# Spectral convolution in low-rank form: spreads placed after the first and third mix pair, small stages at other slots, residual loads issued ahead of mix loads

### Which function is being tuned?

```python
xf = fftshift(fft2(x, norm='ortho'))                    # x: 8 x 256 x 128 x 128, f32
mag = abs(xf).mean(axis=1)
center = mag[:, 7 x 7 around the middle].reshape(B, 49)
params = relu(center @ w1 + b1) @ w2 + b2               # 3 numbers an image
kern = _aniso_kernels(params)                           # one 7 x 7 kernel an image
filt = conv(concat(xf.real, xf.imag), kern)             # zero-padded, the same for all channels
rr, ii = wr applied over the channels of filt's two halves
return ifft2(ifftshift(complex(rr, ii)), norm='ortho').real + x
```

### What was edited?

On TensorE `spread` moves from behind the second mix pair of a unit to behind the first, and `gamma_spread` from behind the fourth to behind the third. VectorE runs `weigh` ahead of the unit's first slot and `gamma_add` between the second and the third. The small stages get other slots. The load queue issues the residual load of a tile number ahead of its mix load. One wait, on the corner map, is added to `gamma`.

```diff
-AT_SPEC, AT_FREQ, AT_HID, AT_PAR, AT_EPS, AT_EPST, AT_TAB, AT_WKN, AT_KN, AT_KAP = 0, 1, 6, 9, 15, 16, 18, 20, 22, 24
-AT_BT = {2: 0, 4: 1, 7: 2, 10: 3}
-AT_BM = {3: 0, 5: 1, 8: 2, 11: 3}
-AT_INIT = {36: 0, 37: 1, 38: 2, 39: 3}
-AT_RAW = {12 + 7 * g: g for g in range(FG)}
-AT_TURN = {14 + 7 * g: g for g in range(FG)}
+AT_SPEC, AT_FREQ, AT_HID, AT_PAR, AT_EPS, AT_EPST, AT_TAB, AT_WKN, AT_KN, AT_KAP = 0, 1, 8, 12, 16, 18, 23, 25, 26, 30
+AT_BT = {2: 0, 4: 1, 6: 2, 10: 3}
+AT_BM = {3: 0, 5: 1, 7: 2, 11: 3}
+AT_INIT = {37: 0, 41: 1, 43: 2, 47: 3}
+AT_RAW = {14: 0, 19: 1, 27: 2, 33: 3, 39: 4, 45: 5, 52: 6, 58: 7}
+AT_TURN = {15: 0, 20: 1, 28: 2, 34: 3, 40: 4, 46: 5, 53: 6, 59: 7}
 AT_LOAD = {7 * g + 2 * i: (g, i) for g in range(FG) for i in range(4)}
-AT_ROUND = {19 + i // 2: range(i, i + 2) for i in range(0, len(TERMS), 2)}
+AT_ROUND = {25 + i // 2: range(i, i + 2) for i in range(0, len(TERMS), 2)}
 FLAT = [t for now in ROUNDS for t in now]
-AT_PAD = {41: 0, 42: 1, 46: 2, 50: 3}
-AT_GT = {43: 0, 44: 1, 48: 2, 52: 3}
+AT_PAD = {49: 0, 52: 1, 54: 2, 57: 3}
+AT_GT = {51: 0, 54: 1, 56: 2, 61: 3}
+
+AT_TOTAL, AT_MAG, AT_CENTRE, AT_RAD, AT_HALF, AT_LAM, AT_EXPO, AT_EXP, AT_NORM, AT_CMAP = 3, 5, 6, 15, 16, 18, 19, 21, 22, 24
...
-FIRST_MIX = {30: 0, 32: 1, 55: 2, 59: 3}
+FIRST_MIX = {32: 0, 40: 1, 50: 2, 58: 3}
...
+                if RS <= t + 13 < TOTAL:
+                    load_res(t + 13)
                 if t + XS < TOTAL:
                     load_mix(t + XS)
-                if RS <= t + 13 < TOTAL:
-                    load_res(t + 13)
...
                     mix(2 * u, 0)
+                if u >= 1:
+                    spread(u - 1)
                 slot(p, s)
                 if 2 * u >= EARLY:
                     mix(2 * u, 1)
-                if u >= 1:
-                    spread(u - 1)
                 slot(p, s + 1)
                 if 2 * u >= EARLY:
                     mix(2 * u + 1, 0)
+                if u >= -GLAG:
+                    gamma_spread(u)
                 slot(p, s + 2)
                 if 2 * u >= EARLY:
                     mix(2 * u + 1, 1)
-                if u >= -GLAG:
-                    gamma_spread(u)
                 slot(p, s + 3)
                 if u >= 0:
                     project(u)
...
             def gamma(k, terms):
 
                 settle()
+                dve.wait_ge(cmap_set, k + 1)
...
             for u in range(-UNITS, NB * UNITS):
                 p, s = u // UNITS, 4 * (u % UNITS)
-                slot(p, s)
                 if u >= 1:
                     weigh(u - 1)
+                slot(p, s)
                 slot(p, s + 1)
-                slot(p, s + 2)
                 if u >= -GLAG:
                     for i in range(4):
                         gamma_add(u, i)
+                slot(p, s + 2)
                 slot(p, s + 3)
```

More of the change, by code:

```diff
@@ L715, in chain @@
                     nc.scalar.activation(power[:], ps[0:32 + CENTRE_PAIRS, A, 0:C], ACT.Square).then_inc(a_read, 1)
-                if s == AT_FREQ + 2:
+                if s == AT_MAG:
                     act.wait_ge(power_set, q + 1)
@@ L719, in chain @@
                                          scale=(1.0 / (P * C)) ** 2).then_inc(mag_set, 1)
-                if s == AT_PAR + 1:
+                if s == AT_RAD:
                     act.wait_ge(rsq_set, q + 1)
                     nc.scalar.activation(pc[:, 14:15], pc[:, 13:14], ACT.Sqrt).then_inc(rad_set, 1)
-                if s == AT_PAR + 3:
+                if s == AT_LAM:
                     act.wait_ge(hsq_set, q + 1)
@@ L726, in chain @@
                     nc.scalar.activation(pc[:, 27:28], pc[:, 2:3], ACT.Exp).then_inc(lam_set, 1)
-                if s == AT_PAR + 6:
+                if s == AT_EXP:
                     act.wait_ge(expo_set, q + 1)
@@ L970, in small @@
             def small(k, s):
-                if s == AT_FREQ + 1:
+                if s == AT_TOTAL:
                     total_power(k)
-                if s == AT_FREQ + 3:
+                if s == AT_CENTRE:
                     centre(k)
@@ L978, in small @@
                     direction(k)
-                if s == AT_PAR + 2:
+                if s == AT_HALF:
                     half_angle(k)
-                if s == AT_PAR + 4:
+                if s == AT_EXPO:
                     exponents(k)
-                if s == AT_PAR + 7:
+                if s == AT_NORM:
                     normalise(k)
-                if s == AT_PAR + 8:
+                if s == AT_CMAP:
                     corner_map(k)
```

### Where does the old version spend its time?

How to read it: one execution, slowest core, us unless ns; L and a number is a source line. 1 busy time by engine, 2 the same in 40 slices (tenths; PEclk the granted TensorE clock), 3 DMA queues, 4 the chain that set the end, 5 groups by cost and what they waited for, 6 DMA issues and landing times.

```text
span 1894.1 us, 35763 instructions
## 1 busy us (share of the span) xinstructions
PE 1742.9 (92%) x14658; PEld 1213.5 (64%) x14658; DVE 1043.9 (55%) x2204; ACT 591.4 (31%) x1017; POOL 751.8 (40%) x516
## 2 busy tenths in 40 slices
PE   4778999999999999998999989999999989999996
PEld 1356666666676666675666756667667667777774
DVE  0235774458545684447744468445774469545452
ACT  1333323333243333332332333333224232332221
POOL 0002344433344343443443424443344434455455
PEclk8979999999999999999999999999999999999998
DMA  9974788888898788888798778888798766788873
GB/s 365 366 282 178 254 307 327 300 284 289 308 322 301 281 287 304 325 274 286 270 322 322 282 241 332 316 317 291 257 329 304 271 222 229 245 291 298 272 240 134
DMA packets 149400, 540.90 MB, mean 286 GB/s; under 512 B 17383, under 2 KB 17646, under 8 KB 149239
## 3 DMA queue, kind: packets, MB, share of 16 engines
q1 hardware_dynamic: 112374, 404.39, 61.4%
q0 software_dynamic: 36864, 134.23, 18.3%
HBM read 404.34 MB, written 134.22 MB: 284 GB/s over the span
## 4 chain that ended last, share of the span: by engine, by line
PE 80%; DVE 11%; issue 3%; DMA 2%; SPq 2%; ACT 1%; POOL 1%; DVEq 0%; ACTq 0%; POOLq 0%
PE ps L457 45%; PE ps L486 7%; PE ps L507 6%; PE ps L474 6%; PE ps L417 5%; DVE zs L955 4%; PE ps L556 3%; DMA xn<-in_xn 1%; SPq L343 1%; PE ps L612 1%; PE ps L444 1%; DVE pc L871 1%; DVE pc L845 1%; PE ps L621 1%; SPq L369 1%
## 5 line engine op out<-in xcount | busy, mean ns | idle before, releaser
L395 POOL TENSOR_TENSOR res<-res,zs 128x1024 f32<-128x1024 f32 x256 | 605.1, 2364 | 1053.5 <-DVE zs L955 1050.7
L457 PE MATMUL ps<-wrt_sb,xc 128*128 128x256 f32 x4096 | 998.2, 391 | 0.0
L457 PEld LDWEIGHTS ps<-wrt_sb,xc 128*128 128x128 f32 x4096 | 755.2, 192 | 224.4 <-issue 123.2
L955 DVE SCALAR_TENSOR_TENSOR zs<-zs,wt,ps 128x256 f32<-128x256 f32 x1024 | 412.5, 477 | 433.6 <-PE ps L486 433.6
L659 ACT ACTIVATE zs<-ps 128x512 f32<-128x512 f32 x512 | 305.6, 597 | 762.1 <-PE ps L457 761.5
L968 DVE TENSOR_TENSOR res<-res,ps 128x512 f32<-128x512 f32 x512 | 317.2, 681 | 254.0 <-PE ps L507 173.7
L398 POOL DMA_DIRECT2D out<-res x256 | 146.4, 572 | 80.8 <-POOL res L395 70.4
L486 PE MATMUL ps<-dsb,expand_sb 8*128 8x256 f32 x2048 | 149.6, 406 | 29.8 <-issue 27.7
L507 PEld LDWEIGHTS ps<-comb_sb,turned 32*128 32x128 f32 x4096 | 127.4, 188 | 42.0 <-issue 30.0
L507 PE MATMUL ps<-comb_sb,turned 32*128 32x128 f32 x4096 | 152.0, 285 | 0.0
L474 PE MATMUL ps<-zs,kn 128*8 128x256 f32 x2048 | 135.4, 382 | 12.6 <-ACT zs L659 12.6
(11 more groups left out here) (122 smaller groups left out, 692.6 us busy)
## 6 DMA issues: line engine op xcount, KB each, us to landing
xc<-in_xc SPq DMA_DIRECT2D x256, 512.0 KB, 4.9
res<-in_xm SPq DMA_DIRECT2D x256, 512.0 KB, 4.7
out<-res POOLq DMA_DIRECT2D x256, 512.0 KB, 5.2
xn<-in_xn SPq DMA_DIRECT2D x224, 512.0 KB, 6.4
res<-in_xn SPq DMA_DIRECT2D x32, 512.0 KB, 13.3
comb_sb<-in_comb SPq DMA_DIRECT2D x1, 256.0 KB
wrt_sb<-in_wrt SPq DMA_DIRECT2D x1, 256.0 KB
wrg_sb<-in_wrg SPq DMA_DIRECT2D x1, 256.0 KB
```

Of the source, the lines that this page charges most:

```text
L395: nc.gpsimd.tensor_tensor(v, v, zs[:, t % ZS, :, :], ALU.add).then_inc(r_add, 1)
L457: last = mm(ps[:, pair, C * i:C * (i + 1)], xc[:, t % XS, h, P * n:P * (n + 1)], wrt_sb[:, h, :], start=(h == 0), stop=(h == CH - 1))
L955: stt(v, v, wt[:, b % 2, n:n + 1], ps[:, 2 + j, C * e:C * (e + 1)], ALU.mult, ALU.add).then_inc(y_set, 1)
```

### How fast was the old version?

| what | value |
|---|---|
| median of 3 runs | 1898.06 us (1888.38 to 1906.5) |
| the profiled execution's own time | 1895.88 us |
| its span | 1894.1 us |
| TensorE matmul busy | 1742.9 us (92%) |
| VectorE busy | 1043.9 us (55%) |
| ScalarE busy | 591.4 us (31%) |
| GpSimd busy | 751.8 us (40%) |
| mean granted TensorE clock | 0.968 |
| HBM traffic | 284 GB/s over the span |

### Did it help?

Run time went down by 1.5%.

| kernel | median | ratio to the kernel before, 95% interval |
|---|---|---|
| before | 1896.92 us (4 runs) | |
| changed | 1868.95 us (4 runs) | 0.9849 [0.9809, 0.9889] |
| changed, second series, before at 1885.61 us | 1864.08 us (4 runs) | 0.9891 [0.9857, 0.9924] |

The change makes the kernel faster, by 1.1 to 1.5%. The runs were taken in three series, and the kernel before itself took 1864 to 1907 us over them, so kernels of different series are compared here by their ratios, and kernels of one series by their times. The ratios are worked out from fast runs alone and can differ by some 0.15% from the quotient of the medians shown.

A forecast was written before the change was run, and what follows sets the result against it. The prediction took TensorE, busy for 92% of the span, to bound the kernel. Its terms, -40 - 14 + 22 + 10 = -22 us, led to a forecast of 1878 us, range 1848 to 1912.

The forecast's parts named there:

- small stages: TensorE's waits at front projection, gather, corner spread and the transpose behind the parameters, together 46 us: new slots take 40 us off.
- spread: TensorE's 27.7 us of spread waits, put down to late residual loads: earlier spreads, stores and residual loads save half, 14 us.
- project: Project right behind the fourth mix pair waits for its eviction: 49 times 0.7 us, 34 against 12.6 us, so 22 more.
- tables: Tables at slot 23 wait for VectorE's normalisation behind the 2.48 us of gamma adds: 10 us more over eight images.
- Only the waits of TensorE can change: Premise: TensorE's instructions stay as they are, so only its waits can change, and each microsecond of them counts in full.
- The prediction's way to the other side: Project's eviction wait costs 1.26 us, 62 us for 49; with part-filled slots and no residual-load gain, about 1920 us.

### Why was the prediction right in its direction, and where its terms missed?

The prediction added up four changes in TensorE's waits: small stages -40 us, spread -14, project +22, tables +10, together -22 us, and forecast 1878 us (1898 - 22 would be 1876). Measured were 1868.95 us, 28 us less than before (ratio 0.9849), and in a second series 21.5 us less (ratio 0.9891).

The main cause of the gain is the new slots of the small stages. With the slots alone changed the kernel took 1827.23 us, ratio 0.9690; with the slots alone put back in the changed kernel it took 1893.85 us, ratio 1.0065. The new places of the spreads give back about half of what the slots gain: with only the places put back the changed kernel took 1831.37 us, ratio 0.9713. The new load queue does not add to the slots by itself, but with the new places it is needed: with only the queue put back the changed kernel took 1894.87 us, ratio 1.0059, so with the old queue the new places take back all that the slots gain.

Point by point:

- Only the waits of TensorE can change, as its instructions stay the same: this is the step that failed. TensorE's busy time moved too, by 6.1 us between the profiles of the two kernels and by 14.7 us when one stage of VectorE was moved, because the granted clock falls behind some of the longer waits. Behind a wait of 1.66 us of the changed kernel it was 0.55, and a project took 1.82 us instead of 0.98 there and a mix pair 3.45 instead of 1.93.
- Small stages, 40 of 46 us of waits gone: right, 44.5 us went, and the four waits are 1.6 us together in the changed kernel and with the slots alone. What the prediction left out is that these waits had a clock price of their own: the front projection took 3.3 to 3.5 us instead of 1.92 behind five of its six waits.
- Spread (the correction brought back), half of its 27.7 us of waits gone because residual loads come earlier: mis-sized, 25.4 us went. The reason was also too simple. Only 19.2 us belong to late residual loads; seven waits of 1.22 us stood behind VectorE's gamma terms. The slots alone bring the spread's wait to 13.4 us. The new places on top of them leave it at 15.5 us, the new queue on top of them at 4.9 us, and all three parts together at 2.3 us. So with the new slots it was the queue and hardly the places that took the rest; with the old slots, places and queue together bring it to 3.2 us, and which of them does it there was not tried.
- Project (the sums made from `zs`) right behind the fourth mix pair, 49 waits of 0.7 us for the eviction against 12.6 us before, +22 us: right, +25.8 us. There are 49 waits of 0.7 us, as counted, and 19 of 0.25 us more, where a short stage fills the slot in part. The 12.6 us of before were mostly another thing: seven waits of 1.5 us, where ScalarE was held by VectorE's parameter stage. With the slots alone project waits 2.1 us, so these went with the slots. The prediction's way to the other side took the mean of these ten waits, 1.26 us, for the price of an eviction; that was a misreading, and an eviction costs project 0.67 us.
- Tables behind VectorE's normalisation, +10 us: this is the term that was mis-sized most. The mechanism is as predicted: the adds of 2.48 us stand ahead of the normalisation, one mix pair doesn't cover them, and the wait is 14.1 us. But with the normalisation one slot earlier the kernel took 1835.75 us against 1864.08 us, so the term is +28 us: 14.2 us of wait and 14.7 us of matmuls at a lower clock.

That the sum came so close is partly luck, as errors cancelled: the spread saved 11 us more than forecast, the tables cost 18 us more, and the old waits that went took slowed matmuls with them, which the sum did not hold at all.

Left open: the new places and the new queue were each not tried alone on the old kernel, the added wait on the corner map was in every changed kernel, and why front loads come later in some executions was not settled. Nor was which waits lower the clock: in a second profile of the changed kernel the granted clock of the 7 to 8 us behind the seven waits for the normalisation, 1.66 to 2.48 us long, was 0.55 five times, 0.78 once and 1.00 once.

### What carries over to other kernels?

A small stage in a hand-ordered program costs the bounding engine nothing only if its input is ready when that engine gets there, so look for waits on such stages one by one and move each by a slot; here that was worth 3.1% by itself. Moving a large piece earlier takes away the cover that it gave the next one: look at what it stood between before moving it. Price a wait of TensorE by what the matmuls behind it take as well as by its length, and put work that another engine waits for ahead of bulk work in an in-order queue.

### What did the hardware show that was not expected?

Waits of some 2 us can double in price through the clock: with seven of them, 14.2 us in all, went 14.7 us of slowed matmuls, and behind one the granted clock was 0.55 for 7.58 us. The length of the wait alone does not tell: behind one of the seven, of 1.75 us, the clock was 1.00; in the kernel before it was 1.00 behind a wait of 2.19 us and 0.78 behind one of 1.21 us. Waits of 0.67 us in every unit left it at 1.00 over 130 us.
